# Moving the first layer norm's output of the MLP forward into the last three attention groups

## The chip, the cores and the metric

One core of a Trainium2 chip runs the whole block. The metric is the device time of one execution in microseconds (us); less is better. The engines are named as in the profile: PE (matrix products; PEld is its weight load), ACT, DVE, POOL, and SP, which only issues transfers. Each engine runs its own instructions in the order in which the program lists them, and waits on semaphores.

## The reference

A cross-attention block with a residual, then an MLP with a residual, on 8 batches of 256 tokens of width 512 (16 heads of 32, inner width 2048):

```python
x = layer_norm(hidden_states, ln1_w, ln1_b)
q = (x @ q_w + q_b)...; k = (ctx @ k_w + k_b)...; v = (ctx @ v_w + v_b)...
attn = softmax(where(mask, q @ k^T * scale, mask_value))
hidden = (attn @ v) @ cproj_w + cproj_b + hidden_states
y = layer_norm(hidden, ln2_w, ln2_b)
out = hidden + gelu(y @ fc_w + fc_b) @ proj_w + proj_b
```

## The kernel before

The attention part goes over 32 groups G = 0 to 31 (8 batches b, 4 groups of 4 heads each); the MLP part goes over 4 chunks of 512 tokens, each in 8 pairs of inner tiles. The middle of the attention is a loop; its last groups (24 to 31) and the start of the MLP are written out by hand in a function `end()` of each engine, which lists the steps of that engine in order. Nothing reorders them.

For each group, PE forms the row maxima's scores (`scores`, L1606, four steps hh) and the transposed scores (`transposed_scores`, L1590, four steps u). ACT takes each of the latter through the exponential twice (`exps`: L789 in float32, L791 in float16), POOL subtracts the two (`low_p`, L652), and once all four differences are there PE multiplies with v (`values`, L1711 and L1713), which DVE collects (`products_out`, L1274). DVE takes the maxima (`maximum`, L1134) and splits them (`split_maxima`), PE turns them (`transpose_max`, L1725), ACT copies them out (`maxima_out`, L833), and a transfer by SP puts them into the stack that `transposed_scores` reads. `exps(G, u)` waits for `low_p` of two steps before. Per batch there are also `transpose_att`, `attention_hi` and `attention_lo`, the output projection `project_c(b, t)` (twelve products) and `add_hidden(b, t)`. `low_parts(31)` (DVE, L1192) is the low half of the last q and k.

The MLP's first chunk needs y, the second layer norm of tokens 0 to 511, in four tiles j. For each, DVE makes the statistics (`ln2_stats(j)`: L1153, L1158, L1160), POOL the inverse root (`ln2(j)`, L608), DVE the normed tile (`ln2_norm(j)`, L1461, into two buffers `yn`), PE turns it (`transpose_y(j)`, L1892, four transposes), ACT scales it into `y_t` (`affine(j)`, L932, four instructions). After all four, ACT rounds y to float16 in four steps (`y0_high(k)`, L978) and DVE takes the rest (`y0_low(k)`, L1403). Then PE starts the first products of the MLP, `plain_products(0)` (L1808 to L1810).

Short-lived results on PE go into two PSUM banks, 6 and 7. The list `END` sets who uses them in which order, and `bank_of` makes PE wait until the user before has been read: `qk` by `low_parts`, `m` by `maxima_out`, `c` by `add_hidden`, `att` by `attention_lo`, `y` by `affine`. Before the change `y` 0 and 2 use bank 6, `y` 1 and 3 bank 7. `WARM` puts dummy products ahead of three steps of the last groups (L1572).

## Time and profile before

| | |
|---|---|
| median of 3 runs | 698.99 us (696.89 to 703.16) |
| the profiled execution | 702.58 us, of which the span of the profile is 700.8 us |
| PE busy | 672.3 us of the span (96%) |
| DVE, ACT, POOL busy | 492.1, 432.7, 344.1 us |
| granted TensorE clock, mean of the execution | 0.985 of full speed |

The span is what the profile covers; the rest of the profiled execution's time lies outside it. Attention takes the first half of the span, the MLP the second. A timeline row has the start in the span, the duration, engine, line and operation, the number of merged instructions, and in brackets the idle time of the engine before it with what ended it.

### The profile page before, as it was taken

What the parts mean: (1) busy time and instruction counts of PE and PEld (TensorE: products, weight loads), DVE (VectorE), ACT (ScalarE), POOL (GpSimd) and SP (SyncE); (2) the same over time, 40 slices, a digit from 0 to 9 for tenths busy, and PEclk for the clock granted to TensorE, in tenths of its full rate; (3) what the DMA queues carried; (4) which work ended last, traced back from release to release, by engine and by line L of the source; (5) the groups of instructions that cost most, each with busy time, mean ns of one, the idle gap of its engine ahead of it and who ended that gap; (6) DMA issues with size and microseconds to landing.
All of it is one profiled execution on the core that took longest, in us unless ns stands there. A gap on an engine that the chain in (4) does not pass through costs nothing.

```text
span 700.8 us, 14947 instructions
## 1 busy us (share of the span) xinstructions
PE 672.3 (96%) x5118; PEld 574.3 (82%) x5118; DVE 492.1 (70%) x1002; ACT 432.7 (62%) x802; POOL 344.1 (49%) x293
## 2 busy tenths in 40 slices
...
GB/s 223 256 218 143 208 138 158 180 174 204 203 168 211 152 205 188 138 138 151 111 122 45 93 119 88 92 132 131 70 61 61 91 61 61 36 56 121 60 31 61
DMA packets 67933, 90.38 MB, mean 129 GB/s; under 512 B 9752, under 2 KB 38808, under 8 KB 67872
## 3 DMA queue, kind: packets, MB, share of 16 engines
...
q0 software_dynamic: 272, 0.54, 0.3%
...
HBM read 68.18 MB, written 20.99 MB: 127 GB/s over the span
## 4 chain that ended last, share of the span: by engine, by line
PE 82%; issue 5%; ACT 4%; DVE 3%; POOL 3%; DMA 2%; SPq 0%; ACTq 0%; POOLq 0%; DVEq 0%
PE psum L1858 8%; PE psum L1860 8%; PE psum L1859 8%; PE psum L1560 7%; PE psum L1561 7%; PE psum L1562 7%; PE psum L1821 5%; PE psum L1822 5%; PE psum L1823 5%; PE psum L1606 3%; PE psum L1590 3%; PE psum L1667 3%; POOL p_lo L652 2%; PE psum L1711 2%; PE psum L1808 2%
## 5 line engine op out<-in xcount | busy, mean ns | idle before, releaser
L652 POOL TENSOR_TENSOR p_lo<-p,p_hi 128x512 f16<-128x512 f32 x128 | 158.6, 1244 | 95.4 <-ACT p_hi L791 90.8
L710 POOL TENSOR_TENSOR w_proj<-w_proj_raw,w_proj 128x512 fp32r<-128x512 f32 x64 | 82.9, 1315 | 188.1 <-ACT w_proj L969 188.1
L1858 PE MATMUL psum<-w_proj,h_hi 128*128 128x512 f32 x256 | 102.9, 402 | 0.0
L1860 PE MATMUL psum<-w_proj,h_lo 128*128 128x512 f32 x256 | 100.0, 391 | 0.0
L1859 PE MATMUL psum<-w_proj,h_hi 128*128 128x512 f32 x256 | 99.6, 389 | 0.0
L789 ACT ACTIVATE p<-psum,maskbias 128x512 f32<-128x512 f32 x128 | 87.5, 684 | 19.2 <-PE psum L1590 17.2
L1134 DVE TENSOR_REDUCE negm<-psum 128x2 f32<-128x512 f32 x128 | 83.4, 681 | 14.2 <-PE psum L1606 14.1
L1821 PE MATMUL psum<-y_hi,w_fc_hi 128*128 128x256 f16 x336 | 91.8, 273 | 0.0
L1822 PE MATMUL psum<-y_lo,w_fc_hi 128*128 128x256 f16 x336 | 91.6, 273 | 0.0
L1823 PE MATMUL psum<-y_hi,w_fc_lo 128*128 128x256 f16 x336 | 91.6, 273 | 0.0
L791 ACT ACTIVATE p_hi<-psum,maskbias 128x512 f16<-128x512 f32 x128 | 87.7, 685 | 0.0
L1442 DVE TENSOR_TENSOR h_lo<-h,h_hi 128x512 fp32r<-128x512 f32 x64 | 41.3, 687 | 52.7 <-ACT h_hi L1026 52.6
L1004 ACT ACTIVATE h<-h,cols,few 128x512 f32<-128x512 f32 x48 | 36.5, 809 | 57.0 <-DVE h L1432 57.0
L1860 PEld LDWEIGHTS psum<-w_proj,h_lo 128*128 128x128 f32 x256 | 48.0, 188 | 10.6
L1859 PEld LDWEIGHTS psum<-w_proj,h_hi 128*128 128x128 f32 x256 | 48.2, 188 | 9.3
L1858 PEld LDWEIGHTS psum<-w_proj,h_hi 128*128 128x128 f32 x256 | 48.1, 188 | 9.4
L1590 PE MATMUL psum<-stacks 99*128 99x256 f32 x256 | 53.6, 303 | 2.2 <-ACT p_hi L791 1.2
L825 ACT ACTIVATE qk<-psum,cols 128x256 fp32r<-128x256 f32 x64 | 26.8, 470 | 46.7 <-PE psum L1562 38.3
L1606 PE MATMUL psum<-stacks 97*128 97x256 f32 x256 | 51.3, 299 | 4.0 <-issue 2.6
L1000 ACT ACTIVATE products<-psum 128x256 f32<-128x256 f32 x24 | 9.2, 383 | 62.3 <-PE psum L1823 62.3
L1711 PE MATMUL psum<-vparts,p_hi 128*128 128x97 bf16 x512 | 44.1, 208 | 1.9 <-POOL p_lo L652 1.2
L1420 DVE TENSOR_TENSOR products<-psum,products 128x256 f32<-128x256 f32 x24 | 10.2, 424 | 50.4 <-PE psum L1823 50.4
...
## 6 DMA issues: line engine op xcount, KB each, us to landing
...
```

What stands on the lines that cost most here:

```text
L652: pool.tensor_tensor(p_lo[:, slot, :], p32[:, u % 2, :], p_hi[:, slot, :], ALU.subtract).then_inc(s["p_lo_done"], 1)
L710: pool.tensor_tensor(w_proj[tile][:, 1, :], w_proj_raw[tile][:, 1, :], w_proj[tile][:, 0, :].bitcast(fp32), ALU.subtract).then_inc(s["proj ...
L789: act.activation(p32[:, u % 2, :], psum[:, ST + kc, :], ACT.Exp, bias=maskbias[:, kc:kc + 1], scale=SCALE32)
L791: act.activation(p_hi[:, p_slot(off, u), :], psum[:, ST + kc, :], ACT.Exp, bias=maskbias[:, kc:kc + 1], scale=SCALE32).then_inc(s["p_hi_do ...
L1134: dve.tensor_reduce(out=negm[:, :, h:h + 1], in_=psum[:, MX + h % 2, :].rearrange("p (t k) -> p t k", t=TT), axis=AX.X, op=ALU.max, negate ...
L1590: ins = nc.tensor.matmul(psum[:, ST + kc, hh * LQ:(hh + 1) * LQ], kst[0:SUBROWS, h, kc * P:(kc + 1) * P], qst[0:SUBROWS, h, :], start=True ...
L1821: nc.tensor.matmul(bank, w_hi, y_hi[c % 2][:, b, k, :], start=(k == 0), stop=False)
L1822: nc.tensor.matmul(bank, w_hi, y_lo[c % 2][:, b, k, :], start=False, stop=False)
L1823: ins = nc.tensor.matmul(bank, w_lo, y_hi[c % 2][:, b, k, :], start=False, stop=(k == 1))
L1858: nc.tensor.matmul(acc, h_hi[:, F % 2, i, cut], w[:, 0, :], start=(p == 0 and i == 0), stop=False)
L1859: nc.tensor.matmul(acc, h_hi[:, F % 2, i, cut], w[:, 1, :], start=False, stop=False)
L1860: return nc.tensor.matmul(acc, h_lo[:, F % 2, i, cut], w[:, 0, :], start=False, stop=(p == PAIRS - 1 and i == 1))
```

## The change

The y steps of the first 512 tokens move forward among the steps of groups 28 to 31, on all four compute engines. All four `y` use bank 7. The scaled y lies in new buffers `y0_t` (where x's transposed copy and v lay) instead of in `y_t` (where part of it lay over q and k), so that `affine(0)` waits for `v_split` and no longer for the last store of q and k. ACT's `fc_high(2)` now waits for the second `fc_low`, which the moved `y0_low` no longer orders. The pieces of the diff below are, in this order: the buffers, `END`, POOL's `end()`, ACT's `affine` and `fc_high`, and one place each of DVE's and PE's `end()`.

```diff
+        y0_t = [sb(f"y0_t{n}", [P, 2, CW], fp32, A3 + at * KB) for n, at in enumerate((20, 28))]
...
-                ("qk", 3, 31), ("c", 0, 5), ("m", 1, 29), ("c", 1, 5), ("att", 0, 6),
-                ("m", 2, 30), ("att", 1, 6), ("y", 0, 0), ("m", 3, 31), ("y", 1, 1),
-                ("y", 0, 2), ("c", 0, 6), ("y", 1, 3), ("c", 1, 6), ("att", 0, 7),
+                ("qk", 3, 31), ("c", 0, 5), ("m", 1, 29), ("y", 1, 0), ("c", 1, 5), ("y", 1, 1), ("att", 0, 6),
+                ("m", 2, 30), ("y", 1, 2), ("att", 1, 6), ("y", 1, 3), ("m", 3, 31),
+                ("c", 0, 6), ("c", 1, 6), ("att", 0, 7),
...
-                roots(); low_p(0, 28, 0); low_p(0, 28, 1); normalise(0, 6, 0); normalise(0, 6, 1); low_p(0, 28, 2); ln2(1); low_p(0, 28, 3)
-                low_p(0, 29, 0); low_p(0, 29, 1); low_p(0, 29, 2); low_p(0, 29, 3); ln2(2)
-                low_p(0, 30, 0); low_p(0, 30, 1); low_p(0, 30, 2); low_p(0, 30, 3); add_c_bias(0, 7, 1); ln2(3)
+                ln2(1); roots(); low_p(0, 28, 0); low_p(0, 28, 1); ln2(2); normalise(0, 6, 0); normalise(0, 6, 1); low_p(0, 28, 2)
+                low_p(0, 28, 3); ln2(3)
+                low_p(0, 29, 0); low_p(0, 29, 1); low_p(0, 29, 2); low_p(0, 29, 3)
+                low_p(0, 30, 0); low_p(0, 30, 1); low_p(0, 30, 2); low_p(0, 30, 3); add_c_bias(0, 7, 1)
...
                 if j == 0:
                     act.wait_ge(s["mlp_columns_loaded"], 3 * 16)
                     act.wait_ge(s["x_lo_done"], B)
+                    act.wait_ge(s["v_split"], B * 2)
+                if j == CH:
                     act.wait_ge(s["qk_stored"], GROUPS * 16)
...
-                    act.activation(y_t[:, k, t * P:(t + 1) * P], bank[:, k * P:(k + 1) * P], ACT.Identity,
+                    to = y0_t[k // 2][:, k % 2, :] if j < CH else y_t[:, k, :]
+                    act.activation(to[:, t * P:(t + 1) * P], bank[:, k * P:(k + 1) * P], ACT.Identity,
...
+                    if p == 2:
+                        act.wait_ge(s["fc_lo_done"], 2)
...
-                rest_of_v(0, 0, 7, 1); third_part(0, 0, 7, 0); split_maxima(0, 29); third_part(0, 0, 7, 1)
+                rest_of_v(0, 0, 7, 1); third_part(0, 0, 7, 0); split_maxima(0, 29); ln2_norm(1, 1); third_part(0, 0, 7, 1); ln2_stats(2)
                 low_parts(0, 31); make_scales(); products_out(0, 27, 0); add_hidden(0, 5, 0); products_out(0, 27, 1); maximum(0, 30, 0)
...
-                transposed_scores(0, 28, 2); transpose_max(0, 29); values(0, 0, 27, 1); scores(0, 30, 0); project_c(0, 5, 1)
-                transposed_scores(0, 28, 3); scores(0, 30, 1); transposed_scores(0, 29, 0); scores(0, 30, 2); transpose_att(0, 6, 0)
+                transposed_scores(0, 28, 2); transpose_max(0, 29); values(0, 0, 27, 1); scores(0, 30, 0)
+                transpose_y(0, 0, bank_of(0, "y", 1, 0)); project_c(0, 5, 1)
+                transposed_scores(0, 28, 3); scores(0, 30, 1); transposed_scores(0, 29, 0); transpose_y(1, 1, bank_of(0, "y", 1, 1))
+                scores(0, 30, 2); transpose_att(0, 6, 0)
...
```

On DVE after group 29's maxima were split (L1143 and L1145; L1150 and L1152 after the change), before the change there follow the last part of v and `low_parts(31)` (L1192, on PE's `qk`):

```order
L1143 CAST m_80<-negm 128x2x4 [waits m_tr,max_taken]
L1145 TENSOR_TENSOR m_80<-negm,m_80 128x2x4 [waits m_hi_done]
L1209 TENSOR_TENSOR vparts_86<-v_75,vparts_86 128x16x32 [waits v_cast]
L1192 SCALAR_TENSOR_TENSOR qk<-psum,cols,qk 128x256 [waits qk_hi_done]
L1192 SCALAR_TENSOR_TENSOR qk<-psum,cols,qk 128x256
L1353 TENSOR_SCALAR few<-few 128x2 [waits roots_made]
L1356 RECIPROCAL few<-few 128x2 [waits scales_made]
```

Now `ln2_norm(1)` (L1468) and the statistics of tile 2 (L1160 to L1167) stand ahead of it:

```order
L1150 CAST m_80<-negm 128x2x4 [waits m_tr,max_taken]
L1152 TENSOR_TENSOR m_80<-negm,m_80 128x2x4 [waits m_hi_done]
L1468 TENSOR_SCALAR yn<-hidden,mv,rstd 128x512 [waits y_rstd]
L1216 TENSOR_TENSOR vparts_86<-v_75,vparts_86 128x16x32 [waits v_cast]
L1160 BN_STATS stats<-hidden 128x6 [waits y_normed,y_rstd]
L1163 MEMSET scratch 128x1 [waits y_stats]
L1165 BN_AGGR mv<-stats 128x2
L1167 TENSOR_SCALAR vareps<-mv 128x1 [waits y_mv]
L1199 SCALAR_TENSOR_TENSOR qk<-psum,cols,qk 128x256 [waits qk_hi_done]
L1199 SCALAR_TENSOR_TENSOR qk<-psum,cols,qk 128x256
L1360 TENSOR_SCALAR few<-few 128x2 [waits roots_made]
```

`low_parts(31)`, `make_scales` and `add_hidden(5, 0)` stand two y steps later; before, these two steps came after group 30's maxima.

On ACT from `exps(28, 3)` on (its two rows are the first two), before the change:

```order
L789 ACTIVATE p_66<-psum,maskbias 128x512 [waits p_lo_done,st_mm]
L791 ACTIVATE p_hi<-psum,maskbias 128x512 [waits pv_mm]
L789 ACTIVATE p_66<-psum,maskbias 128x512 [waits p_lo_done,st_mm]
L791 ACTIVATE p_hi<-psum,maskbias 128x512 [waits pv_mm]
L840 ACTIVATE att_t<-psum 128x512 [waits att_tr,c_proj]
L789 ACTIVATE p_66<-psum,maskbias 128x512 [waits p_lo_done,st_mm]
L791 ACTIVATE p_hi<-psum,maskbias 128x512 [waits pv_mm]
```

And now, with `affine(0)` between `exps(28, 3)` and `exps(29, 0)`, and `affine(1)` behind the latter (three rows each, since the two buffers have names of their own):

```order
L791 ACTIVATE p_66<-psum,maskbias 128x512 [waits p_lo_done,st_mm]
L793 ACTIVATE p_hi<-psum,maskbias 128x512 [waits pv_mm]
L937 ACTIVATE y_t_132<-psum,cols 128x128 [waits v_split,y_tr,x_lo_done,mlp_columns_loaded]
L937 ACTIVATE y_t_132<-psum,cols 128x128
L937 ACTIVATE y_t_133<-psum,cols 128x128 x2
L791 ACTIVATE p_66<-psum,maskbias 128x512 [waits p_lo_done,st_mm]
L793 ACTIVATE p_hi<-psum,maskbias 128x512 [waits pv_mm]
L937 ACTIVATE y_t_132<-psum,cols 128x128 [waits y_tr]
L937 ACTIVATE y_t_132<-psum,cols 128x128
L937 ACTIVATE y_t_133<-psum,cols 128x128 x2
L842 ACTIVATE att_t<-psum 128x512 [waits att_tr,c_proj]
```

Two affines moved ahead of `attention_hi(6, 0)` (L840, now L842); they came behind `exps(30, 0)` and `exps(30, 3)`.

On ACT from the last step but one of the attention, `exps(31, 2)`, to the load of the gelu's table, before the change:

```order
L789 ACTIVATE p_66<-psum,maskbias 128x512 [waits p_lo_done,st_mm]
L791 ACTIVATE p_hi<-psum,maskbias 128x512 [waits pv_mm]
L789 ACTIVATE p_66<-psum,maskbias 128x512 [waits p_lo_done,st_mm]
L791 ACTIVATE p_hi<-psum,maskbias 128x512 [waits pv_mm]
L932 ACTIVATE y_t<-psum,cols 128x128 [waits y_tr]
L932 ACTIVATE y_t<-psum,cols 128x128 x3
L978 ACTIVATE y_hi<-y_t,few 128x512 [waits qk_proj,v_proj,scales_made,y_affine]
L978 ACTIVATE y_hi<-y_t,few 128x512 x3
L1030 ACT_TABLE_LOAD
```

And now, from `exps(31, 1)` on:

```order
L791 ACTIVATE p_66<-psum,maskbias 128x512 [waits p_lo_done,st_mm]
L793 ACTIVATE p_hi<-psum,maskbias 128x512 [waits pv_mm]
L985 ACTIVATE y_hi<-y_t_133,few 128x512 x2
L791 ACTIVATE p_66<-psum,maskbias 128x512 [waits p_lo_done,st_mm]
L793 ACTIVATE p_hi<-psum,maskbias 128x512 [waits pv_mm]
L791 ACTIVATE p_66<-psum,maskbias 128x512 [waits p_lo_done,st_mm]
L793 ACTIVATE p_hi<-psum,maskbias 128x512 [waits pv_mm]
L1037 ACT_TABLE_LOAD
```

`affine(3)` and the four steps of `y0_high`, which came after the last exponential, stand ahead of it.

## Rows read from the trace of the kernel before

**Rows 1.** Busy time in stretches: start and end, length, PE, PEld, DVE, ACT, POOL, clock

```profile
330.00:358.50 28.50, 23.20 (x270) 19.64 (x270) 24.57 (x46) 26.19 (x51) 20.80 (x18) 1.00 0.48 127
...
sum 337.00, PE 337.00 PEld 266.95 DVE 196.03 ACT 168.82 POOL 115.73; mean PE 112.33 PEld 88.98 DVE 65.34 ACT 56.27 POOL 38.58
```

**Rows 2.** Timeline of PE, from group 29's maxima to the MLP's first product

```profile
325.08 0.38 PE L1725 MATMUL psum<-ident,m 128*12 128x128 f32 x2
...
326.21 0.40 PE L1560 MATMUL psum<-w_att,att_t 128*128 128x512 f32 x1
...
337.99 0.60 PE L1892 MATMUL psum<-ident,yn 128*128 128x128 f32 x4
...
345.16 0.74 PE L1590 MATMUL psum<-stacks 99*128 99x256 f32 x4 [0.15 <-DMA stacks<-mrow]
...
354.53 0.22 PE L1711 MATMUL psum<-vparts,p_hi 128*128 128x97 bf16 x1 [1.23 <-POOL p_lo L652]
...
358.57 0.38 PE L1808 MATMUL psum<-y_hi,w_fc_hi 128*128 128x512 f16 x1
```

**Rows 3.** Timeline of ACT over the same stretch

```profile
329.39 0.69 ACT L789 ACTIVATE p<-psum,maskbias 128x512 f32<-128x512 f32 x1 [2.38 <-PE psum L1590]
...
342.50 0.36 ACT L833 ACTIVATE mrow<-psum 12x256 fp32r<-12x256 f32 x1
...
350.69 0.69 ACT L789 ACTIVATE p<-psum,maskbias 128x512 f32<-128x512 f32 x1 [1.16 <-POOL p_lo L652]
...
351.98 0.69 ACT L789 ACTIVATE p<-psum,maskbias 128x512 f32<-128x512 f32 x1
...
353.14 1.51 ACT L932 ACTIVATE y_t<-psum,cols 128x128 f32<-128x128 f32 x4
354.68 2.56 ACT L978 ACTIVATE y_hi<-y_t,few 128x512 f16<-128x512 f32 x4
357.26 1.28 ACT L1030 ACT_TABLE_LOAD   x1
```

**Rows 4.** Timeline of DVE over the same stretch

```profile
323.97 0.87 DVE L1192 SCALAR_TENSOR_TENSOR qk<-psum,cols,qk 128x256 fp32r<-128x256 f32 x2
...
326.12 0.66 DVE L1175 TENSOR_TENSOR hidden<-psum,hidden 128x512 f32<-128x512 f32 x1
...
335.22 0.69 DVE L1153 BATCH_NORM_STATS2 stats<-hidden 128x6 f32<-128x512 f32 x1
...
336.25 0.69 DVE L1134 TENSOR_REDUCE negm<-psum 128x2 f32<-128x512 f32 x1
336.86 0.68 DVE L1260 TENSOR_TENSOR att_t<-psum,att_t 128x512 fp32r<-128x512 f32 x1
...
338.54 1.95 DVE L1134 TENSOR_REDUCE negm<-psum 128x2 f32<-128x512 f32 x3
...
341.23 0.54 DVE L1461 TENSOR_SCALAR yn<-hidden,mv,rstd 128x512 f32<-128x512 f32 x1
...
349.49 1.39 DVE L1461 TENSOR_SCALAR yn<-hidden,mv,rstd 128x512 f32<-128x512 f32 x1
```

**Rows 5.** Timeline of POOL over the same stretch

```profile
338.39 0.56 POOL L608 TENSOR_TENSOR rstd<-vareps,mhalf 128x1 f32<-128x1 f32 x1
339.05 1.16 POOL L652 TENSOR_TENSOR p_lo<-p,p_hi 128x512 f16<-128x512 f32 x1
...
347.66 0.99 POOL L608 TENSOR_TENSOR rstd<-vareps,mhalf 128x1 f32<-128x1 f32 x1
348.63 5.84 POOL L652 TENSOR_TENSOR p_lo<-p,p_hi 128x512 f16<-128x512 f32 x4
```

**Rows 6.** PE's timeline at an early gap, and the stretches behind it

```profile
90.28 0.41 PE L1560 MATMUL psum<-xs,w_att 128*128 128x256 f32 x1 [2.15 <-DVE cs L1253]
...
90.00:91.00 1.00, 0.72 (x4) 0.75 (x5) 1.00 (x3) 0.34 (x1) 1.00 (x2) 0.72 0.99 211
91.00:92.00 1.00, 1.00 (x7) 1.00 (x7) 1.00 (x2) 0.00 (x0) 0.71 (x1) 0.50 0.50 91
```

More of the change, by code:

```diff
@@ L977, in y0_high @@
                     act.wait_ge(s["v_proj"], B * 2)
-                act.activation(y0_hi[:, k, :], y_t[:, k, :], ACT.Copy, scale=scales[:, 1:2]).then_inc(s["y_hi_done"], 1)
+                act.activation(y0_hi[:, k, :], y0_t[k // 2][:, k % 2, :], ACT.Copy, scale=scales[:, 1:2]).then_inc(s["y_hi_done"], 1)
             def y_high(c, n):
@@ L1061, in end @@
                 qk_high(0, 31); mask_columns(0, 7); second_part(0, 0, 7, 1); exps(0, 28, 0); exps(0, 28, 1); maxima_out(0, 29)
[L1062 to L1066 removed]
+                exps(0, 28, 2); exps(0, 28, 3); affine(0, 0, 0, psum[:, MS + 1, :]); exps(0, 29, 0)
+                affine(0, 1, 1, psum[:, MS + 1, :]); attention_hi(0, 6, 0); exps(0, 29, 1); maxima_out(0, 30); exps(0, 29, 2)
+                affine(0, 2, 2, psum[:, MS + 1, :]); attention_hi(0, 6, 1); exps(0, 29, 3); exps(0, 30, 0)
+                affine(0, 3, 3, psum[:, MS + 1, :]); exps(0, 30, 1); exps(0, 30, 2); maxima_out(0, 31); exps(0, 30, 3)
+                y0_high(0); y0_high(1); exps(0, 31, 0); exps(0, 31, 1); y0_high(2); y0_high(3); exps(0, 31, 2); exps(0, 31, 3)
                 gelu_table(); fc_high(2); proj_high(0); gelus(0); attention_hi(0, 7, 0); attention_hi(0, 7, 1); h_high(0)
@@ L1402, in y0_low @@
                 dve.wait_ge(s["y_hi_done"], k + 1)
-                dve.scalar_tensor_tensor(out=y0_lo[:, k, :], in0=y_t[:, k, :], scalar=scales[:, 1:2], in1=y0_hi[:, k, :],
+                dve.scalar_tensor_tensor(out=y0_lo[:, k, :], in0=y0_t[k // 2][:, k % 2, :], scalar=scales[:, 1:2], in1=y0_hi[:, k, :],
                                          op0=ALU.mult, op1=ALU.subtract).then_inc(s["y_lo_done"], 1)
```

25 lines of the change are left out of this document (11 added, 14 removed).

## The prediction

> **What bounds the kernel now.** I began with the busy time in stretches. From 360 us on PE does not stop once: in the three stretches up to 697 us it is busy for all 337.00 of 337.00 us [rows 1]. So from the MLP's first product on, the kernel is as long as PE's list of products, and the change touches none of these. What it can move is the moment at which that list starts: 358.57 us [rows 2]. Whatever that moment gains or loses, the kernel gains or loses.
>
> Before it, from 330 to 358.5 us, PE is busy for only 23.20 of 28.50 us, ACT for 26.19, DVE for 24.57 [rows 1]. There ACT is the nearest to full, with 2.3 us idle. The timelines show how the start of the MLP hangs on ACT. ACT runs its last exponential step, exps(31, 3), from 351.98 us, and ends it when affine(3) starts at 353.14 [rows 3]. POOL's last low_p follows, 348.63 + 5.84 = 354.47 us [rows 5], and PE, which had waited 1.23 us for it, starts values(31, 0) at 354.53 [rows 2]. From there PE works without a gap through values(31, 0), project_c(6, 1) and values(31, 1) to the first product of the MLP: 358.57 - 354.53 = 4.04 us. ACT meanwhile does affine(3), y0_high and the table load [rows 3], beside PE's work: these cost nothing now. So the number to find is the start of exps(31, 3) after the change. What follows it (1.16 us for the step itself, low_p, then 4.04 us of PE) keeps its length.
>
> **First term: the detour on DVE delays exps(28, 3).** In the new order, ln2_norm(1) and ln2_stats(2) stand ahead of low_parts(31). The norm takes 0.54 us when POOL is idle [rows 4], the statistics 335.22 to 336.25 = 1.03 us [rows 4]: low_parts(31) comes 1.57 us later, at 325.54 instead of 323.97. PE's transpose_max(29), at 325.08 before [rows 2], goes into the bank that low_parts empties, and waits until 325.54 + 0.87 = 326.41. Behind it stands the moved transpose_y(0), whose bank add_hidden(5, 0) empties. On DVE that ends 326.12 + 0.66 - 323.97 = 2.81 us after low_parts starts [rows 4], so at 328.35. The four transposes take PE about 0.46 us (the row of four shows 0.60 with the last one's drain [rows 2]). Project_c(5, 1) then starts at 328.35 + 0.05 + 0.46 = 328.86 instead of 326.21, 2.65 us late. ACT's exps(28, 3) waits for the scores behind that projection (it stood idle for 2.38 us for them before [rows 3]), and ACT has nothing in its list that it may do in between: affine(0) is listed behind exps(28, 3). So this term is 2.65 us in full. Bounds: 1.6 (the detour alone, were the bank of transpose_y free) to 3.5 (the norm at 1.39 us [rows 4]).
>
> **Second term: more work ahead of the last exponential.** From exps(28, 3) at 329.39 to exps(31, 3) at 351.98 ACT takes 22.59 us [rows 3]. Affines 0 to 2 lie in it already. Affine(3), 1.51 us, and the four steps of y0_high, 2.56 us [rows 3], now come in front of exps(31, 3): +4.07 us.
>
> **Third term: idle time of ACT, old against new.** The old 2.3 us [rows 1] go: half of it, 1.16 us, was the wait for low_p(31, 0) [rows 3], late on POOL behind ln2(3), which leaves that place. New idle time comes at three places.
> - ln2(3) now stands on POOL ahead of low_p(29, 0), and waits for ln2_stats(3) on DVE, which stands behind split_maxima(30), whose scores stand on PE behind transpose_y(1), which waits for affine(0) to empty the one bank. From the start of exps(28, 3): 1.16 + 1.51 to the end of affine(0), about 3.1 through transposes, scores, maxima and split (an estimate from their rows' few tenths each, the maxima 0.65 by 1.95 for three [rows 4]), 1.03 statistics, 0.56 ln2, 1.16 low_p [rows 4, 5]: 8.5 us with semaphores. ACT's own list up to exps(29, 2) takes some 7.1: three steps of exps, two affines, attention_hi and maxima_out. Idle: 1.0, taking a part of the difference, bounds 0 to 1.7.
> - affine(3) waits for transpose_y(3), behind ln2_norm(3), behind attention_lo(6, 1) and two products_out on DVE: 338.54 - 336.86 = 1.68, then 0.54 to 1.39 for the norm and 0.60 for the transposes [rows 2, 4], 2.8 to 3.7 us after attention_hi(6, 1). ACT has two steps of exps to do meanwhile, 2.32 us. Idle: 1.0.
> - The maxima of group 31 took 2.66 us from ACT's copy to PE (342.50 to 345.16, a transfer [rows 2, 3]). ACT has 2.8 us of work for that time and then needs 0.4 us of PE: idle 0.3.
>
> Together 2.3 us, which cancels the old 2.3.
>
> **Fourth term: the norms beside POOL.** The same ln2_norm took 0.54 us with POOL idle and 1.39 us while POOL ran its four low_p, and these four took 1.46 us each instead of 1.16 [rows 4, 5]. Norms 1 and 3 both fall beside POOL's work now: 0 to 1.7 us. I take 1.0, since one of the two is near a pause of POOL. The Trainium skill, SBUF — State Buffer, section "Who interferes with whom", says that a tensor_scalar of this kind and a GpSimd instruction lock each other out for a whole instruction, the later one waiting; it speaks against putting norms among the groups, and by it the term would be its upper end. The trace agrees with the rule in the row of 1.39 us.
>
> **Edits with no cost.** The buffers y0_t replace y_t one to one. The wait on v_split is over by then: the last part of v is ahead of low_parts(31). fc_high(2) waits for fc_low(1), which DVE still does ahead of y0_low(2) while ACT loads its table (1.28 us [rows 3]); if that cover is gone, the third pair's weights are late, and PE has two pairs of products in front of them. y0_low(3) must end before PE's first product; it ends with add_hidden(6, 0) and products_out(30, 1) beside the 4.04 us of PE.
>
> **The sum.** 2.65 + 4.07 - 2.3 + 2.3 + 1.0 = +7.7 us. The profiled execution would be 702.58 + 7.7 = 710.3 us. That execution lies 3.6 us above the median of the runs shown; against the median the forecast is 698.99 + 7.7 = 706.7 us.
>
> **Rivals.** *The clock falls as well.* transpose_y(1) makes PE stand for some 2.3 us (from its scores to the end of affine(0), 1.16 + 1.51 after exps(28, 3) begins, less what PE still has). A gap of 2.15 us at 88 us was followed by a granted clock of 0.72 and then 0.50, the lower of its two levels (1.2 and 2.4 GHz) [rows 6]; the gaps of up to 1.23 us from 330 us on were not, and the clock there was 1.00 [rows 1, 2]. Then the scores that split_maxima(30) and all behind it need take twice as long: some 2 us more, 708.7. The Trainium skill, TensorE: Matmul & The Clock Gate, section "HAM oscillation", says that a long wait between bursts makes the next burst start at the lower clock; the trace agrees at that one gap.
>
> *The waits are absorbed.* If the first term and the new idle time vanish in slack that I don't see, ACT's list alone remains: +4.07 - 2.3 = +1.8, 700.8 us; anything up to +5 belongs here.
>
> *No loss, but a small gain.* The 2.38 us that ACT waits ahead of exps(28, 3) and the other 2.3 us are 4.7 us, more than the 4.07 us moved. If the affines filled them, exps(31, 3) would not be late, and the wait for low_p(31, 0) of 1.16 us would be gone with ln2(3) (0.99 us [rows 5]): 1.2 us less, 697.8. It decides from the point where exps(28, 3) is not delayed; the order of ACT's list speaks against it, since affine(0) can't run in the first of these gaps.
>
> **How the numbers follow.** Forecast 0.50 (its own range 704.5 to 709), clock 0.18, absorbed 0.25, gain 0.07. One per cent, 7.0 us, is about what a measurement of this kernel can tell from no change. The forecast's sum lies just beyond it: I give 0.38 of its 0.50 and 0.17 of the clock's 0.18 to slower, 0.55. Faster by over 1% would need 7 us, where PE's idle time in the stretch is 5.3 and ACT's 2.3 [rows 1]: 0.03. The rest, 0.42, is within 1%. The range of 700.8 to 711.5 leaves out the gain and the tails of the two outer cases.
>
> **What would show it.** In the profile after: PE waiting for L1192's successor at transpose_max(29) and for add_hidden at transpose_y(0); exps(28, 3) near 332 us behind a gap of 4 us or more; PE waiting for affine at transpose_y(1); POOL waiting for the statistics ahead of low_p(29, 0); ACT waiting for transpose_y(3); the last low_p at about 362 and the first L1808 product (renumbered) at about 366 us, then no idle time on PE. The forecast is wrong if exps(28, 3) starts before 331 us, or if the first product starts before 363.

## The result and the profile after

The changed kernel takes 710.19 us (median of four runs, 704.03 to 712.95), the kernel before beside it 701.08 us (four runs, 696.89 to 705.64). The ratio is 1.0100, its 95% interval 1.0057 to 1.0143: slower by 4.0 to 10.0 us, clear of no change. Ratios here and below leave out a few executions in a slower state of the chip. The forecast was 706.7 against 698.99 us, a ratio of 1.0110.

Single executions differ by several us in the attention part ahead of the change: the fourteen profiled executions of this document start project_qk(31) between 310.5 and 324.3 us. So I compare the stretch from the first product of project_qk(31), the last step that stands alike in both, to the first product of the MLP; all times "after project_qk(31)" below count from its start. This is the stretch in the kernel before (columns as in [rows 1]):

```profile
318.06:358.57 40.51, 35.21 (x371) 30.55 (x370) 35.24 (x71) 35.40 (x70) 30.15 (x26) 1.00 0.49 132
```

And in the changed kernel, with the stretch that answers to [rows 1], four windows of 2 us, and the sum from 360 to 697 us:

```profile
310.49:359.97 49.48, 37.98 (x370) 32.92 (x369) 35.64 (x72) 37.33 (x73) 29.65 (x26) 0.93 0.40 108
330.00:358.50 28.50, 21.33 (x219) 18.39 (x218) 20.66 (x37) 23.35 (x43) 17.18 (x14) 0.88 0.21 64
340.00:342.00 2.00, 2.00 (x34) 2.00 (x31) 1.88 (x6) 2.00 (x6) 0.00 (x0) 0.52 0.00 0
342.00:344.00 2.00, 1.51 (x8) 0.95 (x7) 1.91 (x3) 1.56 (x4) 1.16 (x1) 0.62 0.00 0
346.00:348.00 2.00, 1.50 (x14) 1.23 (x15) 0.26 (x1) 1.54 (x3) 2.00 (x2) 0.73 0.22 62
348.00:350.00 2.00, 2.00 (x28) 2.00 (x26) 1.33 (x3) 2.00 (x5) 2.00 (x3) 0.50 0.71 208
...
sum 337.00, PE 337.00 PEld 266.44 DVE 196.26 ACT 168.01 POOL 115.76; mean PE 112.33 PEld 88.81 DVE 65.42 ACT 56.00 POOL 38.59
```

The stretch is 49.48 - 40.51 = 8.97 us longer, and from 360 us on PE is busy for all 337.00 us, as before. From the MLP's first product to the end of the span it is 342.2 us in both. So the whole loss lies in the stretch. The instructions in it are nearly the same (PE 371 and 370, ACT 70 and 73), and ACT's busy time grew by 1.93 us only. PE's grew by 2.77 us, since products take longer at the lower clock; the rest is waiting. The profiled execution itself took 704.03 us, since it reached project_qk(31) 7.57 us earlier than the profiled one of before. The granted clock, 1.00 in the stretch before, fell twice to the lower of its two levels.

PE's timeline (answers to [rows 2]; lines are renumbered, L1733 is transpose_max, L1900 transpose_y, L1598 transposed_scores, L1719 values, L1816 the MLP):

```profile
319.08 0.38 PE L1733 MATMUL psum<-ident,m 128*12 128x128 f32 x2 [1.40 <-DVE qk L1199]
321.01 0.66 PE L1900 MATMUL psum<-ident,yn 128*128 128x128 f32 x4 [0.65 <-DVE hidden L1182]
321.43 0.47 PE L1568 MATMUL psum<-w_att,att_t 128*128 128x512 f32 x1
...
327.41 0.66 PE L1900 MATMUL psum<-ident,yn 128*128 128x128 f32 x4 [2.28 <-ACT y_t L937]
...
338.91 0.63 PE L1900 MATMUL psum<-ident,yn 128*128 128x128 f32 x4 [1.06 <-issue]
...
346.48 0.87 PE L1598 MATMUL psum<-stacks 99*128 99x256 f32 x4 [1.30 <-DMA stacks<-mrow]
...
350.11 0.50 PE L1568 MATMUL psum<-w_att,att_t 128*128 128x512 f32 x1
...
352.95 0.40 PE L1598 MATMUL psum<-stacks 99*128 99x256 f32 x2
...
355.94 0.22 PE L1719 MATMUL psum<-vparts,p_hi 128*128 128x97 bf16 x1 [1.46 <-POOL p_lo L653]
...
359.97 0.38 PE L1816 MATMUL psum<-y_hi,w_fc_hi 128*128 128x512 f16 x1
```

New waits stand at transpose_max(29), at transpose_y(0), at transpose_y(1) and at transpose_y(3). Project_c(6, 0) runs from 350.11 to 352.95, and the last transposed scores come only behind it. From values(31, 0) to the MLP it is 359.97 - 355.94 = 4.03 us, as before (4.04).

ACT's timeline (answers to [rows 3]; L791 is the exponential, L937 affine, L985 y0_high):

```profile
324.69 0.69 ACT L791 ACTIVATE p<-psum,maskbias 128x512 f32<-128x512 f32 x1 [3.68 <-PE psum L1598]
...
325.85 1.51 ACT L937 ACTIVATE y_t<-psum,cols 128x128 f32<-128x128 f32 x4
...
332.98 0.69 ACT L791 ACTIVATE p<-psum,maskbias 128x512 f32<-128x512 f32 x1 [1.27 <-POOL p_lo L653]
...
339.57 1.50 ACT L937 ACTIVATE y_t<-psum,cols 128x128 f32<-128x128 f32 x4 [1.13 <-PE psum L1900]
...
345.24 1.32 ACT L985 ACTIVATE y_hi<-y_t,few 128x512 f16<-128x512 f32 x2
...
347.01 0.69 ACT L791 ACTIVATE p<-psum,maskbias 128x512 f32<-128x512 f32 x1 [0.46 <-PE psum L1598]
...
349.31 1.34 ACT L985 ACTIVATE y_hi<-y_t,few 128x512 f16<-128x512 f32 x2
...
353.38 0.69 ACT L791 ACTIVATE p<-psum,maskbias 128x512 f32<-128x512 f32 x1 [1.57 <-PE psum L1598]
```

The first row is exps(28, 3): 14.20 us after project_qk(31), before 11.33. The last is exps(31, 3): 42.89, before 33.92. So 2.87 us are lost ahead of exps(28, 3), 28.69 - 22.59 = 6.10 us between the two, and nothing behind.

DVE's timeline (answers to [rows 4]):

```profile
316.08 0.55 DVE L1468 TENSOR_SCALAR yn<-hidden,mv,rstd 128x512 f32<-128x512 f32 x1 [0.17 <-POOL rstd L609]
...
317.14 0.69 DVE L1160 BATCH_NORM_STATS2 stats<-hidden 128x6 f32<-128x512 f32 x1
...
318.16 0.86 DVE L1199 SCALAR_TENSOR_TENSOR qk<-psum,cols,qk 128x256 fp32r<-128x256 f32 x2
...
337.86 0.94 DVE L1468 TENSOR_SCALAR yn<-hidden,mv,rstd 128x512 f32<-128x512 f32 x1
```

POOL's timeline (answers to [rows 5]): the wait of ln2(3) for the statistics, and the last low_p:

```profile
331.21 0.55 POOL L609 TENSOR_TENSOR rstd<-vareps,mhalf 128x1 f32<-128x1 f32 x1 [4.02 <-DVE vareps L1167]
...
354.73 1.15 POOL L653 TENSOR_TENSOR p_lo<-p,p_hi 128x512 f16<-128x512 f32 x1 [1.30 <-ACT p_hi L793]
```

### The profile page after: what moved, and what is told of

It reads as the page before. It is cut to its first block, busy times and chain, and to the rows that moved or that the text cites. A ratio compares the mean times of both kernels' runs of the same rounds, so it can differ in the third digit from the quotient of the medians.

```text
span 702.2 us, 14948 instructions
## 1 busy us (share of the span) xinstructions
PE 671.7 (96%) x5118; PEld 572.0 (81%) x5118; DVE 490.2 (70%) x1002; ACT 432.2 (62%) x802; POOL 343.9 (49%) x293
## 4 chain that ended last, share of the span: by engine, by line
PE 77%; issue 6%; ACT 4%; DVE 4%; DMA 3%; POOL 2%; SPq 2%; ACTq 0%; POOLq 0%; DVEq 0%
PE psum L1866 8%; PE psum L1868 8%; PE psum L1867 8%; PE psum L1568 6%; PE psum L1570 6%; PE psum L1569 6%; PE psum L1829 5%; PE psum L1830 5%; PE psum L1831 5%; PE psum L1598 3%; PE psum L1614 3%; POOL p_lo L653 2%; PE psum L1719 2%; PE psum L1816 2%; PE psum L1818 2%
## 5 line engine op out<-in xcount | busy, mean ns | idle before, releaser
L791 ACT ACTIVATE p<-psum,maskbias 128x512 f32<-128x512 f32 x128 | 87.7, 685 | 22.1 <-PE psum L1598 19.1
L1598 PE MATMUL psum<-stacks 99*128 99x256 f32 x256 | 53.4, 304 | 3.2 <-DMA stacks<-mrow 1.3
L1719 PE MATMUL psum<-vparts,p_hi 128*128 128x97 bf16 x512 | 45.8, 211 | 2.2 <-POOL p_lo L653 1.5
```

Source lines behind the costliest of these rows:

```text
L791: act.activation(p32[:, u % 2, :], psum[:, ST + kc, :], ACT.Exp, bias=maskbias[:, kc:kc + 1], scale=SCALE32)
L1598: ins = nc.tensor.matmul(psum[:, ST + kc, hh * LQ:(hh + 1) * LQ], kst[0:SUBROWS, h, kc * P:(kc + 1) * P], qst[0:SUBROWS, h, :], start=True ...
```

## The experiments

| kernel | what is different | three steps at, us | stretch, us | times the clock fell in it | time against before, 95% interval |
|---|---|---|---|---|---|
| before | | 11.33, 27.65, 33.92 | 40.51 | 0 | |
| after | the change | 14.20, 36.52, 42.89 | 49.48 | 2 | 1.0057 to 1.0143 |
| e1_norm_back | first norm back | 13.06, 35.81, 42.83 | 49.42 | 2 | 1.0059 to 1.0173 |
| e2_high_late | y0_high back | 14.21, 36.98, 41.81 | 48.41 | 1 | 1.0084 to 1.0195 |
| e3_warm | dummies at three places | 15.59, 37.34, 42.82 | 49.40 | 1 | 1.0050 to 1.0117 |
| e4_affine0_first | affine(0) earlier | 14.19, 33.69, 40.77 | 47.36 | 1 | 1.0072 to 1.0148 |
| e8_c6_late | project_c(6, 0) later | 15.68, 38.57, 43.23 | 51.06 | 3 | 1.0059 to 1.0128 |
| e9_norm_back_ln2_late | e1 and ln2(3) later | 13.03, 33.93, 39.38 | 45.98 | 1 | 1.0038 to 1.0100 |
| e10_all | six waits treated | 13.06, 31.99, 36.74 | 43.95 | 1 | 0.9983 to 1.0050 |
| e13_hold_all | dummies in all gaps | 14.22, 35.96, 41.45 | 48.05 | 0 | 1.0036 to 1.0096 |
| e5_buffers_only | old order, new buffers | 11.33, 28.87, 35.17 | 41.75 | 0 | 0.9937 to 0.9994 |
| e11_bias_late | e5, POOL's tail shorter | 11.33, 29.26, 34.10 | 43.67 | 1 | 0.9979 to 1.0042 |
| e12_tile0 | e11, one tile moved | 11.78, 29.39, 34.22 | 42.17 | 0 | 0.9978 to 1.0038 |
| e14_tile0_norm3 | e12, last norm earlier | 11.78, 31.23, 36.06 | 43.62 | 1 | 0.9937 to 0.9985 |

The three steps are exps(28, 3), exps(31, 0) and exps(31, 3), by their starts after project_qk(31). They and the stretch are those of the one profiled execution of each kernel; a fall of the clock is counted where windows of half a us show 0.50. An interval of a ratio is 3 to 8 us wide, so the steps of one or two us are told by the stretch and its rows alone: the ratios of e1, e2 and e4 (1.0116, 1.0140, 1.0110) are no lower than that of the changed kernel (1.0100). And where the clock fell differs from one execution to the next, so two stretches compare only as far as it did the same in both.

**e5_buffers_only: the buffers without the moves.** In the kernel before:

```diff
+                    to = y0_t[k // 2][:, k % 2, :] if j < CH else y_t[:, k, :]
...
+                    act.wait_ge(s["v_split"], B * 2)
+                if j == CH:
                     act.wait_ge(s["qk_stored"], GROUPS * 16)
```

> The kernel before, in its old order, with the changed kernel's buffers y0_t and waits of affine (v_split instead of the last store of q and k) alone. Theory (the new places of the y steps cost, not the buffers): the stretch from project_qk(31) to the first product of the MLP is 40.5 us within 1 us, the time that of the kernel before within 0.5%. Rival (the store or the place of the copy matters): the stretch differs by more than 1.5 us either way.

The stretch is 41.75 us. The 1.24 us over the kernel before stand at one row, group 30's first transposed scores, here of e5 and then of before (PE's timeline):

```profile
334.94 0.51 PE L1594 MATMUL psum<-stacks 99*128 99x256 f32 x2 [1.48 <-DMA stacks<-mrow]
```

```profile
337.16 0.51 PE L1590 MATMUL psum<-stacks 99*128 99x256 f32 x2 [0.27 <-DMA stacks<-mrow]
```

ACT copied the maxima out at 15.88 and 15.87 us after project_qk(31), and PE had them at 20.32 and 19.10: the same transfer took 4.44 and 3.23 us. e11, e12 and e14 show that wait too, so the 40.51 us of the profiled execution of before are a short one of its kind. The theory holds in time (0.35% below), and misses its margin of the stretch by 0.25 us, by that transfer; the buffers cost nothing. Why the time came out 0.1 to 0.6% below before, nothing in the profile shows.

**e1_norm_back: the first term alone taken back.** On DVE:

```diff
-split_maxima(0, 29); ln2_norm(1, 1); third_part(0, 0, 7, 1); ln2_stats(2)
+split_maxima(0, 29); third_part(0, 0, 7, 1)
...
-add_hidden(0, 5, 0); products_out(0, 27, 1); maximum(0, 30, 0)
+add_hidden(0, 5, 0); ln2_norm(1, 1); ln2_stats(2); products_out(0, 27, 1); maximum(0, 30, 0)
```

> The changed kernel, with one thing put back: on DVE ln2_norm(1) and ln2_stats(2) stand behind low_parts(31) and add_hidden(5, 0) instead of ahead of low_parts(31). The measure is the stretch from the first product of project_qk(31) to the first product of the MLP (49.48 us in the changed kernel, 40.51 before). Theory (the first term): low_parts(31) comes 1.57 us earlier, transpose_max(29), transpose_y(0), project_c(5, 1) and exps(28, 3) with it, and nothing takes its place: the stretch is 1.6 to 1.8 us shorter, about 47.8. Rival (the detour is absorbed further on, by the wait for transpose_y(1) or for the late project_c(6, 0)): exps(28, 3) comes earlier all the same, but the stretch is shorter by less than 0.7 us.

The number is that of the rival, but the cause is neither of the two waits that it named. ACT's timeline, exps(28, 3) and exps(29, 2):

```profile
335.26 0.69 ACT L791 ACTIVATE p<-psum,maskbias 128x512 f32<-128x512 f32 x1 [3.99 <-PE psum L1598]
...
344.56 0.69 ACT L791 ACTIVATE p<-psum,maskbias 128x512 f32<-128x512 f32 x1 [1.73 <-POOL p_lo L653]
```

exps(28, 3) starts at 13.06 instead of 14.20 us, but exps(29, 2) at 22.36 instead of 22.49, and the stretch is 0.06 us shorter. The 1.14 us went at scores(30, 2) and (30, 3), which here ran at the low clock, behind the wait of 2.28 us for affine(0) that the changed kernel has too. Windows from 16.0 us after project_qk(31):

```profile
338.20:340.20 2.00, 2.00 (x12) 2.00 (x11) 0.69 (x1) 2.00 (x6) 0.09 (x1) 0.52 1.23 291
340.20:342.20 2.00, 2.00 (x24) 1.88 (x24) 1.54 (x4) 1.95 (x4) 0.00 (x0) 0.63 0.50 120
```

So split_maxima(30), the statistics of tile 3 and ln2(3) were hardly earlier (ln2(3) at 20.59 instead of 20.72 us), and ACT waited for low_p(29, 0) the longer. What e1 gives in an execution whose clock stays up there is not shown.

**e9_norm_back_ln2_late: that wait taken away as well.** On POOL, on top of e1:

```diff
-low_p(0, 28, 3); ln2(3)
-low_p(0, 29, 0); low_p(0, 29, 1); low_p(0, 29, 2)
+low_p(0, 28, 3)
+low_p(0, 29, 0); low_p(0, 29, 1); ln2(3); low_p(0, 29, 2)
```

> The kernel with the norm back (ln2_norm(1) and ln2_stats(2) behind add_hidden(5, 0), whose stretch was 49.42 us although exps(28, 3) came 1.14 us earlier), and ln2(3) on POOL behind low_p(29, 1) instead of ahead of low_p(29, 0). Theory (the 1.14 us were lost again at POOL's wait for ln2_stats(3), where ACT stood 1.73 instead of 1.27 us): without that wait exps(29, 2) starts near 20.7 instead of 22.36 us after project_qk(31), and the stretch is 1.2 to 1.8 us shorter than 49.42. Rival (some other step holds group 29 and 30: transpose_y(3), or project_c(6, 0)): exps(29, 2) comes earlier, but the stretch is shorter by less than 0.6 us.

exps(29, 2) starts at 20.55 us, as the theory had it, although the clock was low at the same place (15.5 to 19 us after project_qk(31)). The stretch is 3.44 us shorter than e1's, more than expected: 1.81 at exps(29, 2), and 1.33 at exps(31, 3), whose wait is 0.65 instead of 1.98 us, since the clock did not fall a second time. That second part is not the edit's: against e13 (below), whose clock did not fall at all, e9 is 2.07 us shorter. So POOL's wait for the statistics had held back what the norm gave. The first and the third term hang together in it, and ln2(3) moved by itself was not run.

**e2_high_late: y0_high back behind exps(31, 3).** On ACT, and in DVE's list likewise:

```diff
-y0_high(0); y0_high(1); exps(0, 31, 0); exps(0, 31, 1); y0_high(2); y0_high(3); exps(0, 31, 2); exps(0, 31, 3)
+exps(0, 31, 0); exps(0, 31, 1); exps(0, 31, 2); exps(0, 31, 3)
+y0_high(0); y0_high(1); y0_high(2); y0_high(3)
```

> The changed kernel, with one thing put back: the four steps of y0_high stand behind exps(31, 3) on ACT, and y0_low(0) and y0_low(1) behind add_hidden(6, 0) on DVE. Theory (the second term as predicted): the 2.56 us of y0_high come off the path in full, the stretch falls from 49.48 to about 46.9 us. Rival (read from the profile after): y0_high(0) and (1) fill a wait for the transfer of group 31's maxima, and exps(31, 3) waits 1.57 us for the scores behind project_c(6, 0) anyway, so that it is 0 to 0.7 us, with a longer wait of ACT at the two places.

The stretch is 1.07 us shorter, between the two, but not by y0_high. ACT's timeline, exps(31, 0), (31, 2) and (31, 3):

```profile
361.23 0.69 ACT L791 ACTIVATE p<-psum,maskbias 128x512 f32<-128x512 f32 x1 [1.70 <-PE psum L1599]
...
363.83 0.69 ACT L791 ACTIVATE p<-psum,maskbias 128x512 f32<-128x512 f32 x1 [0.18 <-POOL p_lo L653]
...
366.06 0.69 ACT L791 ACTIVATE p<-psum,maskbias 128x512 f32<-128x512 f32 x1 [0.97 <-PE psum L1599]
```

Where y0_high(0) and (1) stood, ACT now waits 1.70 us instead of 0.46 for the transfer of group 31's maxima: these two were free. exps(31, 3) still waits for the scores behind project_c(6, 0), and when these come is set by PE's list from the landing of group 31's maxima on, here with its first and its last transposed scores (PE's timeline):

```profile
360.69 0.74 PE L1599 MATMUL psum<-stacks 99*128 99x256 f32 x4 [1.31 <-DMA stacks<-mrow]
...
365.63 0.40 PE L1599 MATMUL psum<-stacks 99*128 99x256 f32 x2
```

That is 4.94 us, at a clock of 1.00; in the changed kernel it is 352.95 - 346.48 = 6.47 us, half of it at 0.50. Of these 1.53 us 0.45 are lost again, since here the clock had fallen ahead of the maxima, which came 36.44 instead of 35.99 us after project_qk(31). What is left, 1.08 us, is all that the stretch gained: it is the clock, and y0_high(2) and (3) were free too, as in the rival.

**e4_affine0_first: affine(0) into ACT's idle time.**

```diff
-exps(0, 28, 2); exps(0, 28, 3); affine(0, 0, 0, psum[:, MS + 1, :]);
+exps(0, 28, 2); affine(0, 0, 0, psum[:, MS + 1, :]); exps(0, 28, 3);
```

> The changed kernel with affine(0) ahead of exps(28, 3) on ACT instead of behind it, in the idle time of 3.68 us before exps(28, 3). Theory: its 1.51 us cost nothing there, and transpose_y(1) finds its bank empty, so that PE's wait of 2.28 us ahead of it goes and with it most of POOL's wait ahead of ln2(3): the stretch falls by 1.5 to 2.8 us. Rival (what follows waits for the transfer of group 31's maxima and for project_c(6, 0), not for ACT): less than 0.7 us.

The theory holds in this execution: 2.12 us. PE has no wait at transpose_y(1), ACT waits 0.43 instead of 1.27 us for low_p(29, 0), and exps(28, 3) is where it was (14.19). Up to exps(31, 0), ahead of which the clock fell neither here nor in e13, it is 2.27 us (33.69 against 35.96). The ratio does not show it.

**e3_warm: dummies where the clock fell.** On PE, where hold(bank, n) issues n dummy products of 128 by 128 into a bank that is free:

```diff
-scores(0, 31, 1); transposed_scores(0, 30, 1); transpose_y(3, 3, bank_of(0, "y", 1, 3))
+scores(0, 31, 1); hold(bank_of(0, "y", 1, 3), 16); transposed_scores(0, 30, 1); hold(psum[:, MS + 1, :], 14)
+transpose_y(3, 3, bank_of(0, "y", 1, 3))
...
-("ST", 31, 0): 18
+("ST", 31, 0): 38
```

> The changed kernel with dummy products more on PE, in the waits behind which its clock fell: 16 ahead of transposed_scores(30, 1), 14 ahead of transpose_y(3), 38 instead of 18 ahead of transposed_scores(31, 0). Theory (the rival of the falling clock is part of the loss): the granted clock stays at 1.00 from 338 us on, group 30's last scores and group 30's values take half their time, project_c(6, 0) ends some 1.6 us earlier and the wait of 1.57 us ahead of exps(31, 3) goes: the stretch falls by 1.5 to 2.5 us. Rival (the list of ACT alone sets the end): the clock stays up, but the stretch changes by less than 0.5 us.

Inconclusive as it stands. The clock stayed up at the treated places, but in this execution it fell at project_c(5, 1), 10 to 13.5 us after project_qk(31), behind the waits of 1.38 and 0.65 us ahead of it: exps(28, 3) started at 15.59 us, 1.39 later than in the changed kernel, and from there on the stretch was 1.47 us shorter. Hence the next one.

**e13_hold_all: dummies in all the gaps.** Besides those of e3 at its three places, and with waits that the banks are free:

```diff
+hold(psum[:, MX, :], 20); transpose_max(0, 29)
...
+scores(0, 30, 0); hold(psum[:, MX + 1, :], 10); transpose_y(0, 0, bank_of(0, "y", 1, 0))
...
+transposed_scores(0, 29, 0); hold(psum[:, PV, :], 34); transpose_y(1, 1, bank_of(0, "y", 1, 1))
```

> The changed kernel with dummy products in all the gaps of PE that stood ahead of a low clock so far: 20 ahead of transpose_max(29), 10 ahead of transpose_y(0), 34 ahead of transpose_y(1), 16 ahead of transposed_scores(30, 1), 14 ahead of transpose_y(3). With dummies at the later places alone (e3_warm) the clock fell at project_c(5, 1) instead, and the stretch was 49.40 us as without them. Theory (the low clock is a part of the loss wherever it falls): the clock stays at 1.00 through the whole stretch, which is 1.2 to 2.5 us shorter than 49.48, 47.0 to 48.3; what is left, 6.5 to 7.8 us over the kernel before, is the price of the order. Rival (the low clock falls into slack): the clock stays up, and the stretch is still above 48.8 us.

The theory holds. The whole stretch, dummies included:

```profile
316.69:364.74 48.05, 41.74 (x485) 36.73 (x484) 36.79 (x72) 37.38 (x73) 30.13 (x26) 1.00 0.36 99
```

The clock is 1.00 throughout, and the stretch 1.43 us shorter than the changed kernel's: that is what its two falls of the clock cost, 0.6 ahead of exps(31, 0) and 0.9 behind it. exps(31, 3) waits 0.69 instead of 1.57 us. The ratio agrees in its direction (1.0066 against 1.0100, with intervals that overlap). The order alone costs 48.05 - 40.51 = 7.54 us in these executions.

**e8_c6_late: the wait ahead of exps(31, 3).** On PE:

```diff
-transposed_scores(0, 31, 2); project_c(0, 6, 0); transposed_scores(0, 31, 3)
+transposed_scores(0, 31, 2); transposed_scores(0, 31, 3); project_c(0, 6, 0)
```

> The changed kernel with project_c(6, 0) behind transposed_scores(31, 3) on PE instead of ahead of it, where PE waits 1.46 us and does 1.29 us of dummies for the last low_p. Theory (the wait of 1.57 us ahead of exps(31, 3) in the changed kernel is on the path and was missed by the prediction): exps(31, 3) follows exps(31, 2) at once, the last low_p comes 1.3 to 1.6 us earlier and the stretch is 1.2 to 1.7 us shorter, 47.8 to 48.3. Rival (the wait only stands for a half-clock stretch that another execution has not): exps(31, 3) waits less than 0.5 us either way and the stretch is within 0.5 us of 49.48, or moves only with the places where the clock is low.

Half right: exps(31, 3) does follow exps(31, 2) at once (from exps(28, 3) it is 27.55 us to it instead of 28.69), but the stretch grew by 1.58 us. 1.48 us were lost to a low clock at project_c(5, 1), as in e3. And the gain went on POOL (its timeline, from 43.45 us after project_qk(31)):

```profile
356.78 3.53 POOL L653 TENSOR_TENSOR p_lo<-p,p_hi 128x512 f16<-128x512 f32 x2 [0.81 <-ACT p_hi L793]
```

The last two low_p took 3.53 us for both, beside fc_low(1) on DVE, which in the changed kernel was over by then; the last one ended 3.75 us after the start of exps(31, 3) instead of 2.50.

**e10_all: six waits at once.** It joins the edits of e1, e9, e2, e4, e8 and the 38 dummies ahead of transposed_scores(31, 0), and puts ln2_norm(3) ahead of attention_lo(6, 1):

```diff
-maximum(0, 31, 0); attention_lo(0, 6, 1); products_out(0, 28, 0); products_out(0, 28, 1); ln2_norm(3, 3)
+maximum(0, 31, 0); ln2_norm(3, 3); attention_lo(0, 6, 1); products_out(0, 28, 0); products_out(0, 28, 1)
```

> The changed kernel with six of its waits treated at once: ln2_norm(1) and ln2_stats(2) behind add_hidden(5, 0); ln2(3) behind low_p(29, 1); ln2_norm(3) ahead of attention_lo(6, 1); affine(0) ahead of exps(28, 3); y0_high behind exps(31, 3); project_c(6, 0) behind transposed_scores(31, 3); and 38 instead of 18 dummies ahead of transposed_scores(31, 0). All four tiles of y still go ahead of the last exponentials. Theory (the loss is these waits and the y0_high steps, 6 to 8 us together, and ACT's list is all that is left): a stretch of 41.5 to 43.5 us, within 3 us of the kernel before (40.51), and a time within 0.5% of it. Rival (one bank for y, or PE's longer list, holds it by itself): the stretch stays above 45 us.

43.95 us, 0.45 above the theory's range and far under the rival's 45, with the time that of the kernel before. It is 5.53 us shorter than the changed kernel and 4.10 shorter than e13, the measure without the changed kernel's low clock. Which of the six edits gave how much is not shown, nor what the 2.20 us over e5 are. The one bank for y does not hold the loss by itself: it is still the only one.

**e11_bias_late, e12_tile0, e14_tile0_norm3: is there a better place?** All three start from e5. e11, on POOL:

```diff
-low_p(0, 30, 3); add_c_bias(0, 7, 1); ln2(3)
+low_p(0, 30, 3); ln2(3)
...
-low_p(0, 31, 2); low_p(0, 31, 3)
+low_p(0, 31, 2); low_p(0, 31, 3); add_c_bias(0, 7, 1)
```

> The kernel before in its old order, with the buffers y0_t, and on POOL add_c_bias(7, 1) behind low_p(31, 3) instead of ahead of ln2(3) and low_p(31, 0). Theory (the idle time of 1.16 us that ACT spent ahead of exps(31, 2) was POOL's work, and could be had without moving y): from exps(31, 0) to the first product of the MLP 11.5 to 11.9 us instead of 12.86 in the kernel before. Rival (ACT's wait goes, but POOL's list or DVE's y0_low sets the end): 12.4 us or more. In time 0 to 0.3% faster than the kernel before, which three rounds could hardly tell.

From exps(31, 0) to the end of the last low_p it is 7.50 us instead of 8.76: the old 1.16 us could be had by itself. But from exps(31, 0) to the MLP it took 14.41 us. That lies in the rival's range, but not by its cause: POOL's list was over, and y0_low ended 1.2 us ahead of the first product. transpose_y(3) now waits (PE's timeline) and the clock fell behind it:

```profile
351.00 1.02 PE L1896 MATMUL psum<-ident,yn 128*128 128x128 f32 x4 [2.34 <-DVE hidden L1179]
```

e12, on top of that, moves one tile. On PE (transpose_y(0) and a wait for affine(0) ahead of scores(30, 1)) and on ACT:

```diff
-scores(0, 30, 0); project_c(0, 5, 1)
+scores(0, 30, 0)
+pe.wait_ge(s["max_taken"], 30 * 4); transpose_y(0, 0, psum[:, MX + 1, :]); project_c(0, 5, 1)
...
-exps(0, 28, 2); exps(0, 28, 3); exps(0, 29, 0)
+exps(0, 28, 2); affine(0, 0, 0, psum[:, MX + 1, :]); exps(0, 28, 3); exps(0, 29, 0)
```

> The kernel e11_bias_late with one tile of y moved: transpose_y(0) on PE behind scores(30, 0), into the second bank of the maxima's scores, which nobody has to empty first, and affine(0) on ACT ahead of exps(28, 3), in the 2.38 us that ACT waits there. The other three tiles stay in the old places. Theory (a y step is free only where the engine stands idle and its bank is empty): exps(28, 3) comes 0.4 to 0.6 us later than in the kernel before, exps(31, 0) 0.9 to 1.1 us earlier, and the stretch is 38.2 to 39.6 us (40.51 before), the time 0.2 to 0.4% below that of the kernel before. Rival (the scores of the maxima or the transfers hold group 29, not ACT's list): exps(31, 0) is not earlier than 27.4 us, and the whole gain is that of e11_bias_late.

exps(28, 3) starts at 11.78 us (0.45 later), as said. But exps(31, 0) is at 29.39, later than in e11 (29.26), and the stretch 42.17 us instead of 38.2 to 39.6: the rival holds. ACT waits 1.72 us ahead of exps(30, 0) for the transfer of the maxima, as in e5 and e11, and where affine(0) stood, ahead of exps(30, 2), now 0.62 for the scores.

e14 treats transpose_y(3), on DVE:

```diff
-products_out(0, 30, 0); first_high(1); fc_low(1)
-ln2_norm(3, 3); add_hidden(0, 6, 0); products_out(0, 30, 1)
+products_out(0, 30, 0); ln2_norm(3, 3); first_high(1); add_hidden(0, 6, 0)
+fc_low(1); products_out(0, 30, 1)
```

> The kernel e12_tile0 with one step more: on DVE ln2_norm(3) stands ahead of first_high(1), and add_hidden(6, 0) ahead of fc_low(1). In e12_tile0 PE stood 2.35 us ahead of transpose_y(3) for add_hidden(6, 0), behind the last exponentials, so that 5.28 us lay between the last low_p and the first product of the MLP instead of 4.10. Theory (the tile that a y step must not be late for is the last one): transpose_y(3) waits less than 1.2 us, 4.0 to 4.2 us lie between the last low_p and the first product, and the stretch is 40.6 to 41.3 us instead of 42.17. Rival (fc_low(1) beside low_p slows both, or ACT's y0_high is what the first product waits for): the wait goes, but the stretch stays above 41.8 us. In time 0.1 to 0.2% less than e12_tile0, below what the rounds can tell.

The wait is as expected (PE's timeline), and 4.09 us lie between the last low_p and the MLP:

```profile
355.85 0.66 PE L1896 MATMUL psum<-ident,yn 128*128 128x128 f32 x4 [0.55 <-DVE hidden L1179]
```

The stretch missed its range all the same, 43.62 us: this execution had a low clock from 23 to 26.5 us after project_qk(31), behind a wait of 1.69 us for the maxima's transfer, and exps(30, 2) waited 2.19 us. In time e14 is the fastest here beside e5, 0.15 to 0.63% under the kernel before, and so faster than both kernels. The profile does not show from where: its stretch is longer than the one before, and its profiled execution was the slowest of twelve (706.90 us). That e5 and e14 have nearly the same ratio, with no tile moved and with one, leaves open whether the moved tile has a part in it.

## Why the prediction was right

**The bound** held: PE's list from the MLP on is unchanged, and the stretch ahead of it carries the loss. The marks in microseconds that the prediction set (exps(28, 3) near 332, the first product at about 366, and wrong if the latter came before 363) were those of an execution that reaches project_qk(31) at 318.06. The one after was 7.57 us earlier there; moved by that, exps(28, 3) stands at 332.26 and the first product at 367.54. Read literally, 324.69 and 359.97 would both have refuted the forecast; such marks should count from an event.

**First term**, 2.65 us: 2.87 measured, by the steps that were named (low_parts(31) 1.76 us later, 1.40 us at transpose_max(29), 0.65 at transpose_y(0)). But it did not come off by itself: e1 gave 0.06 us, and only e9, with the wait for ln2(3) gone as well, 2.07 against e13.

**Second term**, 4.07 us: affine(3) with 1.50 us stood in ACT's list as said. y0_high was costed in full at 2.56 us and was worth nothing (e2). Its first half fills the wait for group 31's maxima: the third term counted these steps among the 2.8 us of work that cover the transfer, so that I charged them as work and did not credit the wait that they took the place of. Its second half I charged without asking what else exps(31, 3) would wait for; it ends ahead of the scores behind project_c(6, 0).

**Third term**, zero: the old wait of 1.16 us for low_p(31, 0) went. New waits came where they were said to: 1.27 us for low_p(29, 0) (1.0 said), 1.13 for transpose_y(3) (1.0), 0.46 for the transfer of group 31's maxima (0.3). Another 0.44, ahead of exps(30, 2), is the low clock: it is gone in e13. Missed was a fourth, 1.57 us ahead of exps(31, 3): PE does project_c(6, 0), 2.84 us, ahead of the last scores. Before the change these scores were early, here in PE's timeline of before:

```profile
350.14 0.40 PE L1590 MATMUL psum<-stacks 99*128 99x256 f32 x2
```

ACT was then behind affine(2) and in its wait for low_p(31, 0), which ended at 350.69 [rows 3] (ACT's timeline of before):

```profile
348.00 1.53 ACT L932 ACTIVATE y_t<-psum,cols 128x128 f32<-128x128 f32 x4
```

I let the old wait go and did not ask what was late next. 0.9 us of the new one is the low clock, the rest the order (0.69 us in e13). So the term is not zero: from exps(28, 3) on ACT waits 4.87 us, before 2.18.

**Fourth term**, 1.0 us: about 0.4. ln2_norm(1) took 0.55 us, just ahead of POOL's next low_p, and only ln2_norm(3) 0.94 instead of 0.54 beside two low_p that took 1.23 each instead of 1.16. Before the change the two norms had taken 1.23 and 1.39 us. The Trainium skill's rule (SBUF — State Buffer, "Who interferes with whom") is that the one that comes first holds the other out until its instruction ends. ln2_norm(3) started 0.49 us into a low_p, so by the rule it would have lost some 0.7 us, an estimate from these rows; they show 0.40.

**The sum**, 7.7 us: right in size, 7.0 by the ratio. Of the stretch's 8.97 us, 1.43 are the clock (e13), 1.24 lie in the short transfer of the execution before (e5), and the order is 6.30 (e13 against e5, both at a clock of 1.00). These are 2.89 us up to exps(28, 3), 4.20 from there to exps(31, 0), and 0.81 less than nothing from there to exps(31, 3): the move did shorten the last group, and cost more ahead of it. What was priced too high (y0_high by 2.56, the norms by 0.6) was made up by the unforeseen wait and the clock. So the mechanism was right, the term of y0_high was not, and the closeness of the sum is partly luck.

**The rival of the clock** came true beside the forecast, at other places than it named. Behind the 2.28 us at transpose_y(1) the clock stayed at 1.00 in the changed kernel, and fell behind the same wait in e1 and e9. So with 2.34 and 2.35 us at transpose_y(3): it fell in e11 and not in e12. In the eight kernels of the new order without dummies in all gaps it fell one to three times, at 10, 15.5 to 18, 29 to 31 or 35 to 38 us after project_qk(31); in the five that start from the old order twice in all (e11, e14), both times behind a wait of PE that is longer than in the kernel before. The Trainium skill (TensorE: Matmul & The Clock Gate, "HAM oscillation") speaks of bursts behind long waits that start at the lower clock; the runs agree that a wait goes ahead of each fall (0.6 to 2.3 us here), and not that each wait has one.

**The absorbed waits and the gain** did not come. e4 shows the part of the gain's rival that was true: affine(0) was free in the gap ahead of exps(28, 3), had it been listed there.

Open: what ln2(3) later would give by itself, without the norm put back, was not run; nor was e8 with fc_low(1) out of the last low_p's way; nor what y0_high costs once project_c(6, 0) no longer holds exps(31, 3).
